# Time-major convolutions on 128 lanes: an audio tower whose partitions hold quarter sequences

### What is the reference?

```python
CONVS = [(128, 10, 5)] + [(128, 3, 2)] * 4 + [(128, 2, 2)] * 2      # channels, taps, stride
h = x[:, None, :]                                                  # x: [64, 4000], float32
for w, g, b, s in zip(conv_ws, ln_gs, ln_bs, strides):
    h = _conv1d(h, w, s)
    h = jnp.swapaxes(h, -2, -1)
    h = _fp32_layernorm(h, g, b)
    h = jnp.swapaxes(h, -2, -1)
    h = jax.nn.gelu(h, approximate=False)
h = jnp.swapaxes(h, 1, 2)
h = _fp32_layernorm(h, fln_g, fln_b) @ proj_w + proj_b             # [64, 12, 192]
h = h + attention(_layernorm(h))
h = h + experts(_layernorm(h))
```

### Which lines change?

The 128 partitions of a group are now 128 lanes: 32 sequences times four quarters, each quarter long enough for three of the 12 tokens, with overlaps recomputed. Two passes of 32 sequences take the place of eight tiles. A layer goes time by time: a block is one time of all 128 lanes, read whole from a ring of the layer before. The samples stay on the chip: 85 samples of a lane are split into parts by GpSimd, TensorE turns windows of 25 samples (100 rows with the four part products), and one product of 512 columns gives four times of layer 0. In the layers of three taps a block that feeds two outputs is one product of 256 columns. The 1e-5 of the norm is added as a 129th column of the squares instead of by GpSimd. All loops over groups are written out. Attention steps of pass 0 (four runs of 96 tokens) are spread over the slots of pass 1; those of pass 1 come after all groups, each step for four runs in turn with their own buffers. The common expert is cut in parts of 3 and 5 runs, before 3, 3 and 2.

```diff
-NT = 8
-BT = BATCH // NT
+BT = 8
+NT = BATCH // BT
+NPASS, NSEG = 2, 4
+NSQ = P // NSEG
+TIMES = [207, 103, 51, 25, 12, 6, 3]
+RING = [20, 20, 20, 16, 12, 6, 0]
+STEP = [4, 4, 4, 4, 4, 2, 1]
 LAG = 3
...
-PARTS = ((0, 3), (3, 6), (6, NT))
+PARTS = ((0, PART), (PART, NT))
...
+            def lanes(p, lo, hi):
+                return bass.AP(a["x"].tensor, p * NSQ * SAMPLES + lo, [[HOP, NSEG], [SAMPLES, NSQ], [1, hi - lo]])
...
             def conv(n, g):
...
+                if l == 0:
+                    v = unit_of(g)
+                    pe.wait_ge(act_done, NTURN["unit", v] + 1)
+                    nc.tensor.matmul(o[:, 0:count * C], xT[:, v % XTR, t0 // STEP[0] % UNIT, :], w0t[:, 0:count * C],
+                                     start=True, stop=True).then_inc(conv_done, 1)
+                    return
...
-                for j in range(count):
-                    for tap in range(taps):
-                        lo = st * (start + per * j) + tap
-                        src = h[layer - 1][:, lo:lo + st * (per - 1) + 1:st]
-                        last = nc.tensor.matmul(y[idx][0:per, j * C:(j + 1) * C], src, wt[:, TAP0[layer] + tap, :],
-                                                start=(tap == 0), stop=(tap == taps - 1))
-                last.then_inc(conv_done, 1)
...
+                for i in range(2 * count + 1):
+                    if i % 2:
+                        taps, lo, hi = slice(at, at + 1), i // 2, i // 2 + 1
+                    else:
+                        taps = slice(at + 1 + (i == 0), at + 3 - (i == 2 * count))
+                        lo, hi = max(i // 2 - 1, 0), min(i // 2 + 1, count)
+                    last = nc.tensor.matmul(o[:, lo * C:hi * C], h[l - 1][:, (base + i) % RING[l - 1], :],
+                                            wt[:, taps, :].rearrange("p t c -> p (t c)"), start=(i == 0),
+                                            stop=(i == 2 * count), skip_group_check=True)
+                last.then_inc(conv_done, 1)
...
+            def turn_unit(v):
...
+                for j in range(n):
+                    src = x4[:, v % XTR, HOPS * j:HOPS * j + SPAN, :].rearrange("p s d -> p (s d)")
+                    last = nc.tensor.transpose(tr[m % TRBUF][0:4 * SPAN, j * P:(j + 1) * P], src, ident[:, :])
+                last.then_inc(tr_done, 1)
...
-                gp.tensor_tensor(varv[0:per, idx, 0:count], ssum[0:per, idx, 0:count], ceps[0:per, 0:count],
-                                 ALU.add).then_inc(varv_done, 1)
...
+            for k, g in enumerate(SLOTS):
+                if g:
+                    conv(INDEX[g], g)
...
+            for step in STEPS:
+                for r in range(RUNS_A_PASS, NT):
+                    tokens(step, r)
```

More of the change, by code:

```diff
@@ L33 @@
 WR = 2
[L36 to L55, removed]
@@ L82 @@
[L82 to L92, removed]
@@ L93 @@
[L93 to L137, removed]
-    return slots + [None] * LAG
[L141 to L156, removed]
+NPASS, NSEG = 2, 4
+NSQ = P // NSEG
+TL = TOK // NSEG
+RUNS_A_PASS = NT // NPASS
+HOP = 320 * TL
+LANE = 320 * (TL - 1) + 400
@@ new lines, with cut @@
+TIMES = [207, 103, 51, 25, 12, 6, 3]
+assert all((n - 1) * s + k == m for n, m, (k, s) in zip(TIMES, [LANE] + TIMES, CONVS))
+PITCH = [208, 104, 52, 28, 12, 6, 3]
+RING = [20, 20, 20, 16, 12, 6, 0]
+STEP = [4, 4, 4, 4, 4, 2, 1]
+RING0 = [sum(RING[:l]) for l in range(7)]
+LAG = 3
+YBUF, SQBUF, XHBUF, TRBUF = 4, 2, 2, 2
+SPAN = 25
+HOPS = 20
+UNIT = 4
+WIDE = HOPS * (UNIT - 1) + SPAN
+PART_LEAD = 3
+XTR = 2
+LEAD = 4
+def cut(p, l):
+    return [(p, l, t, min(STEP[l], TIMES[l] - t)) for t in range(0, TIMES[l], STEP[l])]
@@ new lines, in sources, with replaced @@
+def sources(g):
+    p, l, t, c = g
+    lo, hi, s = 2 * t, 2 * (t + c - 1) + CONVS[l][0], STEP[l - 1]
+    return [(p, l - 1, q, min(s, TIMES[l - 1] - q)) for q in range(lo // s * s, hi, s)]
+EVERY = {(p, l): cut(p, l) for p in range(NPASS) for l in range(7)}
+TARGETS = {}
+for q in EVERY.values():
+    for g in q:
+        for s in sources(g) if g[1] else []:
+            TARGETS.setdefault(s, []).append(g)
+def replaced(g):
+    p, l, t, c = g
+    at = p * PITCH[l] + t - RING[l]
+    if l == 6:
+        return []
+    return [o for q in range(NPASS) for o in EVERY[q, l] if q * PITCH[l] + o[2] < at + c and q * PITCH[l] + o[2] + o[3] > at]
@@ new lines, in arranged, with may @@
+def arranged():
+    left = {k: list(v) for k, v in EVERY.items()}
+    at, slots = {}, []
+    def may(g):
+        if any(t not in at for o in replaced(g) for t in TARGETS.get(o, [])):
+            return False
+        return g[1] == 0 or all(s in at and at[s] + LAG < len(slots) for s in sources(g))
+    while any(left.values()):
+        firsts = [left[p, l][0] for p in range(NPASS) for l in range(6, 0, -1)
+                  if left[p, l] and not any(left[q, l] for q in range(p))]
+        deep = [g for g in firsts if may(g)]
+        flat = [left[p, 0][0] for p in range(NPASS) if left[p, 0]][:1]
+        flat = [g for g in flat if may(g)]
+        pick = (flat or deep or [None])[0] if not deep or (slots[-1] and slots[-1][1] > 0) else deep[0]
+        if pick:
+            left[pick[0], pick[1]].pop(0)
+            at[pick] = len(slots)
+        slots.append(pick)
+    return slots + [None] * LAG
@@ new lines, with unit_of @@
+SLOTS = arranged()
+NS = len(SLOTS)
+GROUPS = [g for g in SLOTS if g]
+NG = len(GROUPS)
+INDEX = {g: n for n, g in enumerate(GROUPS)}
+AT = {g: k for k, g in enumerate(SLOTS) if g}
+UNITS = [(p, u) for p in range(NPASS) for u in range((len(EVERY[p, 0]) + UNIT - 1) // UNIT)]
+UNIT_AT = [AT[EVERY[p, 0][u * UNIT]] - LEAD for p, u in UNITS]
+def unit_of(g):
+    return UNITS.index((g[0], g[2] // STEP[0] // UNIT))
+TURNS = [("unit", v) for v in range(len(UNITS)) if UNIT_AT[v] < 0]
+for k in range(NS):
+    if k >= LAG and SLOTS[k - LAG]:
+        TURNS.append(("group", INDEX[SLOTS[k - LAG]]))
+    TURNS += [("unit", v) for v in range(len(UNITS)) if UNIT_AT[v] == k]
@@ new lines @@
+NTURN = {x: m for m, x in enumerate(TURNS)}
+HEAD_UNITS = sum(x[0] == "unit" for x in TURNS[:2])
+assert len(NTURN) == NG + len(UNITS)
+for k, g in enumerate(SLOTS):
+    if g and g[1] == 0:
+        assert k > UNIT_AT[unit_of(g)], g
+STEPS = ["turn_h", "stat_h", "power_h", "norm_h", "turn_norm_h", "affine_h", "project",
+         "stat_1", "power_1", "norm_1", "turn_1", "copy_1", "qkv", "split_heads",
+         "scores", "mask", "less_max", "exp", "turn_probs", "copy_probs", "values",
+         "divide", "turn_heads", "copy_heads", "out_project", "residual", "power_2",
+         "norm_2", "turn_2", "copy_2", "logits", "keep_logits"]
@@ L157 @@
+PACE, PACE_LATE = 1.0, 1.6
+PART = 3
+ITEM_MIN, ITEM_PACE = 0, 1.0
+L0_DONE = AT[EVERY[NPASS - 1, 0][-1]]
+STEPS_AT = [[] for _ in range(NS)]
+free = AT[EVERY[0, 6][-1]] + LAG + 1
+credit = 0.0
+for r in range(RUNS_A_PASS):
+    for step in STEPS:
+        STEPS_AT[free].append((step, r))
+        credit += 1.0
+        if credit >= (PACE if free < L0_DONE else PACE_LATE):
+            credit = 0.0
             free += 1
-    free += LAST_STEPS[free:] != []
-PARTS = ((0, 3), (3, 6), (6, NT))
+assert free < NS, free
@@ L282, in audio_tower @@
-        xn3_ = sb("xn3", [M, RUNS, D + 1])
-        xn3 = xn3_[:, 1:RUNS, :]
+        xt = sb("xt", [P, NT * M])
+        xtb = sb("xtb", [D1 + 1, NT * M])
+        acc = sb("acc", [M, NT, D])
+        SETS = NT - RUNS_A_PASS
+        names = (("xn", 1), ("kT", 1), ("vv", 1), ("oo", 1), ("t1", 3), ("pT", 3))
+        size = sum(n for _, n in names) * D
+        first = sb("run0", [P, size])
+        TAIL0 = RING0[2] * C
+        assert TAIL0 + (SETS - 1) * size <= sum(RING) * C
+        areas = [first[:, :]] + [hall[:, TAIL0 + b * size:TAIL0 + (b + 1) * size] for b in range(SETS - 1)]
@@ new lines, in audio_tower @@
+        part_of = [{}, {}, {}, {}]
+        for b in range(SETS):
+            lo = 0
+            for name, n in names:
+                part_of[b][name] = areas[b][:, lo:lo + n * D]
+                lo += n * D
+        xn, vv, oo = ([part_of[b][name][0:M, :] for b in range(SETS)] for name in ("xn", "vv", "oo"))
+        kT = [part_of[b]["kT"].rearrange("p (a m) -> p a m", a=2) for b in range(SETS)]
+        t1, pT = ([part_of[b][name][0:M, :].rearrange("p (h m) -> p h m", h=NH) for b in range(SETS)] for name in ("t1", "pT"))
@@ new lines, in audio_tower @@
+        act = sb("act", [P, SETS, 2, M])
+        qm = sb("qm", [P, SETS, NH, M])
+        stats = sb("stats", [M, SETS, 6])
+        mv = sb("mv", [M, SETS, 2])
+        veps = sb("veps", [M, SETS])
+        rs = sb("rs", [M, SETS])
+        mx, den, rden = (sb(name, [M, SETS, NH]) for name in ("mx", "den", "rden"))
+        hc = hall[:, 0:NF * TOKENS].rearrange("p (f t) -> p f t", f=NF)
+        assert NF * TOKENS <= TAIL0
+        assert ITEM_AT[0] > max(AT[g] for p in range(NPASS) for g in EVERY[p, 2])
@@ L336, in audio_tower @@
         s_wscaled = sem("s_wscaled")
```

(238 more changed lines are left out.)

584 lines of the change are left out of this document (231 added, 353 removed).

### Where does the old version spend its time?

One profiled execution on the slowest core, in us unless ns is written; L12 is line 12 of the kernel. 1 busy time (PEld: TensorE's weight loads), 2 busy tenths in 40 slices (PEclk: granted clock), 3 DMA queues, 4 the chain that ended last, 5 costly groups with the idle time before them and its releaser, 6 DMA issues.

```text
span 868.3 us, 15352 instructions
## 1 busy us (share of the span) xinstructions
PE 748.7 (86%) x5078; PEld 676.0 (78%) x5079; DVE 402.5 (46%) x948; ACT 352.8 (41%) x656; POOL 324.2 (37%) x622
## 2 busy tenths in 40 slices
PE   1445766699999999999999999999998888769994
PEld 0335756699998999999999899999888765559994
DVE  3233523256565755665555566566353342422211
ACT  1222423244655665565465465556343322121110
POOL 2222534244564455455445446536322201030111
PEclk9999958699999999999999999999998986878998
DMA  2442666422222122222122212221000000034442
GB/s 92 140 137 94 224 177 174 124 81 68 70 84 68 62 88 62 70 81 68 64 69 82 64 67 84 68 67 42 2 1 1 1 1 0 1 91 112 146 141 69
DMA packets 26955, 68.09 MB, mean 78 GB/s; under 512 B 4815, under 2 KB 17533, under 8 KB 26284
## 3 DMA queue, kind: packets, MB, share of 16 engines
q1 hardware_dynamic: 25452, 63.93, 23.2%
q0 software_dynamic: 1456, 3.75, 1.4%
q10 hardware_dynamic: 16, 0.00, 0.0%
HBM read 59.25 MB, written 8.43 MB: 78 GB/s over the span
## 4 chain that ended last, share of the span: by engine, by line
PE 76%; DMA 16%; DVE 2%; ACT 2%; issue 2%; SPq 1%; POOL 1%; DVEq 0%; POOLq 0%; ACTq 0%
PE ps L688 33%; DMA xring<-sample_parts 14%; PE ps L703 11%; PE ps L677 10%; PE ps L888 3%; PE ps L797 2%; PE ps L877 2%; PE ps L878 2%; PE ps L735 1%; PE ps L743 1%; PE ps L790 1%; PE ps L734 1%; PE ps L791 1%; PE ps L755 1%; SPq L469 1%
## 5 line engine op out<-in xcount | busy, mean ns | idle before, releaser
L688 PE MATMUL ps<-wt,h 128*128 128x128 f32 (+2 forms) x2496 | 330.2, 290 | 7.7 <-ACT h L1251 7.7
L688 PEld LDWEIGHTS ps<-wt,h 128*128 128x128 f32 (+2 forms) x2496 | 316.4, 199 | 10.4 <-issue 9.5
L977 DVE TENSOR_REDUCE ssum<-sq 128x3 f32<-128x384 f32 (+5 forms) x256 | 148.1, 578 | 291.7 <-ACT sq L1237 290.2
L1237 ACT ACTIVATE sq<-ps 128x384 f32<-128x384 f32 (+5 forms) x256 | 131.2, 513 | 353.9 <-PE ps L688 217.0
L558 POOL TENSOR_TENSOR rstd<-varv,neghalf 128x3 f32<-128x3 f32 (+5 forms) x256 | 227.7, 890 | 20.1
L555 POOL TENSOR_TENSOR varv<-ssum,ceps 128x3 f32<-128x3 f32 (+5 forms) x256 | 49.9, 195 | 386.6 <-DVE ssum L977 385.7
L1251 ACT ACTIVATE h<-ps,lncol 128x384 f32<-128x384 f32 (+5 forms) x256 | 173.4, 678 | 16.8 <-PE ps L703 12.4
L677 PE MATMUL ps<-w0t,xring 40*128 40x128 f32 x400 | 117.1, 406 | 72.3 <-DMA xring<-sample_parts 72.2
L677 PEld LDWEIGHTS ps<-w0t,xring 40*128 40x128 f32 x400 | 99.1, 310 | 93.0 <-issue 79.8
L986 DVE TENSOR_TENSOR xh<-ps,rstd 128x384 f32<-128x384 f32 (+5 forms) x256 | 147.9, 578 | 13.1 <-POOL rstd L558 12.1
L703 PE MATMUL ps<-ident,xh 128*128 128x128 f32 (+2 forms) x824 | 144.0, 290 | 1.3 <-ACT h L1251 1.1
(11 more groups left out here) (197 smaller groups left out, 537.5 us busy)
## 6 DMA issues: line engine op xcount, KB each, us to landing
xring<-sample_parts SPq DMA_DIRECT2D x112, 300.0 KB
xring<-sample_parts SPq DMA_DIRECT2D x15, 400.0 KB
W2s<-in_L_ffn_W_dram SPq DMA_DIRECT2D x9, 576.0 KB, 13.8
h<-in_L_ffn_W_dram SPq DMA_DIRECT2D x13, 384.0 KB
sample_parts<-W2s SPq DMA_DIRECT2D x4, 750.0 KB, 7.3
h<-in_L_ffn_W_dram SPq DMA_DIRECT2D x13, 192.0 KB
sorted_tokens<-zero POOLq DMA_DIRECT2D x1, 1254.5 KB, 14.0
h<-sorted_tokens SPq DMA_DIRECT2D x13, 96.0 KB
```

Source lines behind the costliest of these rows:

```text
L688: last = nc.tensor.matmul(y[idx][0:per, j * C:(j + 1) * C], src, wt[:, TAP0[layer] + tap, :], start=(tap == 0), stop=(tap == taps - 1))
L977: nc.vector.reduce_sum(ssum[0:per, idx, 0:count], sq[0:per, idx % SQBUF, 0:w].rearrange("p (j c) -> p j c", c=C), axis=X).then_inc(ssum_do ...
L1237: nc.scalar.activation(sq[0:per, idx % SQBUF, 0:w], y[idx][0:per, 0:w], ACT.Square).then_inc(sq_done, 1)
```

### How long did it take before?

| | |
|---|---|
| device time, median of 3 runs (lowest to highest) | 866.83 us (862.62 to 866.85) |
| span of the profiled execution | 868.3 us |
| TensorE (PE) busy | 748.7 us, 86% |
| VectorE (DVE) busy | 402.5 us, 46% |
| ScalarE (ACT) busy | 352.8 us, 41% |
| GpSimd (POOL) busy | 324.2 us, 37% |
| products of layers 1 to 6, L688, 128 columns each | 2496 records (two for one float32 product) |
| products of layer 0, L677, 128 columns each, float32r | 400 records |
| turning back, L703 | 824 records |
| groups (squares, sums, powers) | 256 |
| PE waiting for rows of samples ahead of L677 | 72.2 us, 21 times, longest 11.3 us |

### What was expected?

TensorE's work and the sample path were taken to set the time. Start 18, groups 455, waits 30, drain 20, attention 65 and end 116 us were summed to about 705; the forecast said 712 us, range 665 to 775.

### Faster or slower?

The edit saved 4.7% of the run time.

The changed kernel takes 821.83 us (median of 4 runs, 820.13 to 827.4), the one before 864.73 us beside it: a ratio of 0.9526, 95% interval 0.9479 to 0.9573. The profiled execution spans 819.9 us against 868.3. Beside the experiments the kernel before took 850.93 to 874.28 us in 14 runs (medians of seven 865.85 and 860.18), and the ratios to it compare fast runs alone.

The account below looks back on a forecast made before the run.

Parts of the forecast that it names:

- some 70: TensorE, whole kernel: some 70 us of work leave it, layer 0, turns and layers 1 to 6 together.
- the start: Start of the kernel: 18 us in the sum, with 15 to 20 us of TensorE's standing left there.
- new waits in the groups: Groups: flat and deep ones alternate with a lag of three, so 30 us of new waits were allowed.
- the drain: End of pass 1: 20 us allowed for draining its groups.
- losing case: Groups: wide products keep their price, the chain sets about 3 us a group; 640 us, about 870 in all; slower 0.07.
- The 455: Groups: 455 us, with four attention runs and a part of the common expert included.
- The price of the wide product: Layer 0: 104 products of 512 columns at a quarter of the column price, about 25 us; 90 us at full price.
- The price of the deep products: Layers 1 to 6: columns, not weight loads, seem to set it; 2364 column blocks, 271 us, 15 less.
- The attention alone: After the groups: four attention runs alone, step by step, at a clock as low as 0.72, 65 us.
- The end: Last stretch: five runs of the common expert instead of two add 8 us to 108 us, 116 us.

### Why was the prediction wrong?

The direction was right: 712 us were forecast, 665 to 775, and 821.83 were measured, 43 us less than before instead of 153. The terms of the forecast add up to 704 us; for the 8 us above them no reason was given.

**What made the kernel faster.** Work left TensorE: its busy time fell by 76.8 us, and I had put some 70. It also no longer waits for rows of samples, 72 us before. With the first product at 9.2 us the start came better than the 18 us forecast, though TensorE still stood for 19 of the first 50 us. This is read from the two traces; no run put the old sample path back.

**Where the rest of the gain went, the main cause of the miss.** I allowed 30 us for new waits in the groups (up to four blocks of 128 lanes that are squared, summed, scaled and turned together). Up to the last product of layer 0 TensorE stood for 102.9 us, because two circles of waits hold the groups; with 17 us in the drain it stood for 120 us where 50 were allowed. One is VectorE's new order, scaling ahead of the next sum, which makes it sit out GpSimd's power in most groups (150 of some 200): sum 0.68, power 1.01, scaling 0.69 us and the handing over come to 2.41 us from group to group, against 2.1 us of TensorE's work. The other is the distance of four slots between a group and what it reads, at which TensorE waits for the GELU of a group that it has just turned. With VectorE's old order alone the changed kernel took 802.14 us instead of 821.83, with a distance of five slots alone 813.81, with both 750.05 us. So 72 of the 110 us by which the time lay above the forecast are these two circles. I had compared VectorE's busy time with TensorE's, and named the chain of square, sum, power and scaling as a way to lose, but in the sum I priced it by throughput and did not read the two swapped calls in VectorE's loop. That losing case put the groups at 640 us, about 3 us each; with their drain they took 616.8 us, 2.88 us for each of 214. So its pace came nearer than the forecast's, and I held it for unlikely; its other condition, that wide products keep their price, did not come. That the swap costs time by itself was shown in the kernel before: with its scaling put ahead of the next sum it went from 865.85 (the median of seven runs beside it, 851.14 to 872.26) to 894.77 us.

**The work in the groups.** The sum had 455 us for TensorE's work in the groups, the attention and the part of the expert among them. The trace has 497.2 us (420.91 up to the last product of layer 0, 76.30 behind it), 42 us more. The 455 also did not fit the saving of 70 us: 748.7 us less 70, less all of the 65 and 116 us put down for attention and end, leaves 498. The wide products account for 8 of the 42 us; the granted clock was 0.96 and 0.88 in the two stretches, against 0.99 in the loop of before, and what it cost was not parted from the rest.

**The price of the wide product.** I put one of 512 columns at a quarter of the old price per column, 25 us in all, because it is wide. The old price was itself read too low: 217 ns from a share of the chain of waits, which counts only what lies on the chain, where four products hold TensorE for 1.04 us, 260 ns each. The wide product holds TensorE for 0.32 us, 33 us in all, near enough. But four products of 128 columns in its place took 0.48 us where four of before took 1.04, and the kernel kept its time (822.69 us). The old price was not one of columns. The loads of weights that went with it took 310 ns on average when they picked every fifth sample from the rows, and 201 ns for the narrow products of the changed layout, which read a block whole. That is the likely cause, but it is not shown: rows per product changed too (40 to 100), and no run parted them.

**The price of the deep products.** I held that columns and not weight loads set it, so that wide products of 256 columns bring little: at the full clock (99 to 117 us of the changed kernel, 473 to 487 and 320 to 328 us of the one before) a group of four outputs of three taps holds TensorE, up to its next work, for 2.63 to 2.71 us with 18 records, where 24 of before took 2.85 to 2.94: a quarter fewer records, 5 to 10% less time. That step held.

**The attention alone.** 65 us were forecast for four runs after the groups, at a clock as low as 0.72; it took 81.5 us. The granted clock was 0.52 over the whole stretch, about its lower level of 1.2 GHz, after a drain of the groups in which TensorE had stood for 17 of 93 us. A product of 96 columns (the queries and keys) takes 467 ns there and took 287 ns in the loop of before. So the clock fell below the 0.72 that I had allowed for, which is the likely reason for the 16 us. The end took 112.4 us for 116.

**What stays open.** With both circles mended the kernel, at 750.05 us, is still 38 us above the forecast, and its span 45 us above the sum of the terms. Of these 16 us are the attention's. In the groups and their drain TensorE works for 483.1 us, 28 above the 455, and still stands for 45 us up to the last product of layer 0 and 19 us after it, 14 above the 50 allowed for new waits and drain. The start gives back 9 us and the end 4. Neither the work above the term nor the waits were taken apart, and more buffers of scaled groups than two were not tried.

### What carries over to other kernels?

Busy shares of half an engine say nothing about a pace when work goes around between engines in a fixed order: add up one full turn (sum, power, scaling and each handing over) and compare it with the bottleneck's work per turn. Put work of the next group between an engine's request and its answer, and read a diff for swapped calls as carefully as for new ones. When one mended wait gives little, look for a second circle of the same length before dropping the theory: here 20 and 8 us alone were 72 us together.

### What did the runs show of the hardware?

A load of weights for a product that takes every fifth float32 (steps of 20 bytes, 40 rows) took 310 ns on average, every second one (8 bytes, 128 rows, the layers of before) 200 ns, adjacent ones 191 to 203 ns (100 and 128 rows). The Trainium skill, "SBUF — State Buffer", section "Door 1: The DMA port swizzle", states lines of 16 bytes that an access must hit twice to run at full rate. The rows agree: at 8 bytes two elements share a line, at 20 bytes none do. The product's price went with the loads, 0.26 us at 310 ns and 0.12 us at 201 ns, with the same 128 columns, though the rows changed with the step. The step is not all that sets a load's time: those of the turns, of 128 adjacent columns too, took 142 ns.

TensorE's busy time misleads at a low clock: in the attention stretch it is busy for 87% (71.07 of 81.50 us) with 281 instructions, in the loop of before for 99% with 3193 in 430 us.
